# Slots laid out in blocks and placed by head group; the first tile's expanded Q made by one-hot products

**Profile.** The page is one execution under the profiler, slowest core; times in us unless marked ns, Lnnn a source line. Parts: engine busy times, 40 slices in busy tenths (PEclk is TensorE's granted clock), DMA queues, the critical chain, the costliest instruction groups (busy, mean ns, idle before and its releaser), DMA issues.

```text
span 395.9 us, 9462 instructions; the slowest of 8 cores (391.2 to 395.9 us)
## 1 busy us (share of the span) xinstructions
PE 315.0 (80%) x3952; PEld 261.0 (66%) x3952; DVE 232.1 (59%) x624; ACT 152.5 (39%) x358; POOL 30.0 (8%) x32
## 2 busy tenths in 40 slices
PE   7888391999999999967826899897875829996874
PEld 5668281899999987845725676775664626774653
DVE  5675542465445554842336888895537618986535
ACT  2333210144333343441212666566561303545660
POOL 7000000096204000000000000000000000000000
PEclk9899666899999999986577999999997578999999
DMA  7620376705022000012011000000000296000000
GB/s 159 189 105 0 86 176 137 161 2 110 2 50 61 2 2 2 2 22 60 2 38 44 2 2 3 2 2 2 2 0 0 81 159 82 2 3 2 0 2 27
DMA packets 19145, 17.65 MB, mean 45 GB/s; under 512 B 1184, under 2 KB 18080, under 8 KB 18464
## 3 DMA queue, kind: packets, MB, share of 16 engines
q1 hardware_dynamic: 19104, 17.05, 19.5%
HBM read 12.59 MB, written 4.46 MB: 43 GB/s over the span
## 4 chain that ended last, share of the span: by engine, by line
PE 61%; ACT 13%; DVE 11%; DMA 8%; issue 5%; SPq 1%; ACTq 0%; DVEq 0%
PE SB L859 10%; PE MB L961 8%; PE SB L881 8%; PE SB L830 6%; ACT PT L1084 5%; PE SB L842 4%; ACT sq L1161 4%; DMA QH<-q_scratch 3%; DMA QO<-slots_q 2%; PE TB L871 2%; PE SB L902 2%; DVE MX L1247 2%; PE SB L961 2%; PE SB L834 2%; PE SB L752 2%
## 5 line engine op out<-in xcount | busy, mean ns | idle before, releaser
L1084 ACT ACTIVATE PT<-SB 128x512 f32<-128x512 f32 x156 | 84.8, 594 | 111.1 <-PE SB L881 111.0
L1247 DVE TENSOR_REDUCE MX<-SB 128x128 bf16<-128x512 f32 (+3 forms) x122 | 100.1, 824 | 25.1 <-PE SB L830 13.0
L1255 DVE TENSOR_REDUCE NM<-TB 128x2 bf16<-128x256 bf16 (+2 forms) x83 | 38.7, 466 | 37.2 <-PE TB L871 36.9
L881 PE MATMUL SB<-negident_b,NM 128*128 128x256 bf16 (+1 forms) x372 | 49.1, 259 | 3.6 <-DVE NM L1255 3.5
L830 PE MATMUL SB<-QO,KO 128*128 128x128 bf16 x368 | 35.1, 229 | 20.7 <-DMA KO<-slots_k 8.1
L859 PE MATMUL SB<-QH,W 128*128 128x128 f32 x320 | 48.7, 290 | 0.0
L830 PEld LDWEIGHTS SB<-QO,KO 128*128 128x128 bf16 x368 | 23.4, 102 | 33.5 <-issue 20.0
L859 PEld LDWEIGHTS SB<-QH,W 128*128 128x128 f32 x320 | 41.3, 196 | 0.0
L961 PE MATMUL MB<-PT,VO 128*16 128x128 f32 x1088 | 36.5, 274 | 1.5 <-DVE xb L1409 0.6
L881 PEld LDWEIGHTS SB<-negident_b,NM 128*128 128x128 bf16 x372 | 30.9, 98 | 9.8 <-DVE NM L1255 5.9
L842 PE MATMUL SB<-QP,KP 128*128 128x64 bf16 x512 | 28.9, 196 | 8.4 <-issue 8.4
(11 more groups left out here) (212 smaller groups left out, 394.9 us busy)
## 6 DMA issues: line engine op xcount, KB each, us to landing
QH<-q_scratch SPq DMA_DIRECT2D x4, 1024.0 KB, 8.5
W<-packed_dram SPq DMA_DIRECT2D x1, 1874.0 KB, 12.6
PT<-packed_dram SPq DMA_DIRECT2D x1, 968.5 KB, 8.6
W<-packed_dram SPq DMA_DIRECT2D x1, 932.0 KB, 6.9
slots_k<-K SPq DMA_DIRECT2D x4, 192.0 KB, 5.2
slots_q<-Q SPq DMA_DIRECT2D x4, 192.0 KB, 2.9
KP<-slots_k SPq DMA_DIRECT2D x4, 192.0 KB
QP<-slots_q SPq DMA_DIRECT2D x4, 192.0 KB
```

The source lines that it names most:

```text
L881: ins = pe.matmul(dst, NM[:, r, i:i + 1].broadcast_to([P, P]), negident_b[:, :].unsqueeze(1).broadcast_to([P, reps, P]), start=False, stop ...
L1084: act.activation(probs(a, 2 * it + hg)[:, t, h0:h0 + nh, i0:i0 + ni], slots(a, r)[:, t, :, :], ACT.Exp, scale=8.0 ** -0.5).then_inc(draine ...
L1247: ins = dve.tensor_reduce(dst, src, AX.X, ALU.max)
L1255: dve.tensor_reduce(NM[:, r, 0:q], TB[:, 0:P * q].rearrange("p (q j) -> p q j", q=q), AX.X, ALU.max).then_inc(rowmax_ready, 1)
```

**Old kernel.**

- median of 3 runs: 397.1 us (396.87 to 397.19)
- profiled execution, its own time: 397.66 us
- its span on the slowest core: 395.9 us (cores 391.2 to 395.9)
- TensorE busy: 315.0 us, 80%
- VectorE busy: 232.1 us, 59%
- ScalarE busy: 152.5 us, 39%
- GpSimd busy: 30.0 us, 8%
- granted TensorE clock, mean of that core: 0.903

**Task.**

```python
x = x + attn_a(layernorm(x))        # causal, one head
x = x + bitlinear_ffn(layernorm(x))
x = x + attn_b(layernorm(x))        # POS: 16 heads of 8, scores + Q . rel_table[clip(i - j + 127, 0, 254)]
x = x + bitlinear_ffn(layernorm(x))
x = x + attn_full(layernorm(x))     # FULL: 16 heads of 4
x = x + adapters(layernorm(x))
x = x + attn_window(layernorm(x))   # WINDOW: 16 heads of 8, keys j with i - 128 <= j <= i
x = x + adapters(layernorm(x))

def scores_pos(Q, rel_table):       # part of attn_b, b h i d and i j d
    rel_emb = rel_table[clip(pos[:, None] - pos[None, :] + 127, 0, 254)]
    return einsum('bhid,ijd->bhij', Q, rel_emb)
```

**Patch.** Slot storage in DRAM becomes one tensor for each part, so that a row of heads and tokens of a part lies in one piece, and the operands in SBUF are addressed by part in the same way. `place` is split in two head groups, each with semaphores of its own, and the scores wait at the first unit of each head group for that group alone. Tile 0 of Q no longer goes through `q_out`, `qh_load` and `qh_mask`: 16 float32 products of the stored projection QF with one-hot matrices (`picks`, built by GpSimd in the space of QO) write it to PSUM, and VectorE multiplies it by the pattern on its way out. The 90 `warm` transposes ahead of POS go; the 40 ahead of WINDOW stay.

```diff
-    return [..., ("proj_v", a, p), ("place_k", a, p), ("place_q", a, p)]
+    return [..., ("proj_v", a, p), *[e for g in range(2) for what in "kq" for e in places(what, a, p)[g::2]]]
...
-    ahead[0] = ahead[0][6:] + [("qh_load", 0)]
+    ahead[0] = ahead[0][6:]
     order.some(stagger(1, *ahead))
-    order.some([("warm", WARM_UNITS[POS])] + [("relclip", n) for n in range(RELCLIP)] + [("qh_mask", 0, 0), ("qh_mask", 0, 1)])
+    order.some([("qh_make", 0, 0), ("qh_make", 0, 1)] + [("relclip", n) for n in range(RELCLIP)]
+               + [("qh_make", 1, 0), ("qh_make", 1, 1)])
...
-    slot_scratch = {(what, a): nc.dram_tensor(f"slots_{what}{a}", (SLOTS, DHEAD[a] * H, T), ...)
+    slot_scratch = {(what, a, p): nc.dram_tensor(f"slots_{what}{a}_{p}", (SLOTS, DHEAD[a] * H, P * (hi - lo)), ...)
...
-        def place(engine, what, a, p):
+        def place(engine, what, a, p, hg):
...
-            nh = H // halves_in(a)
+            half = H // halves_in(a)
+            nh = half // 2
             for u in range(halves_in(a)):
-                h0 = nh * u if what == "q" else 0
-                src = slot_scratch[what, a][:, :, cols(p)].rearrange("s (d h) t -> (s d) h t", h=H)[:, nh * u:nh * u + nh, :]
-                engine.dma_start(dst[ROWS * u:ROWS * u + SLOTS * DHEAD[a], h0:h0 + nh, cols(p)], src).then_inc(arrived[what, p], 16)
+                c = half * u + nh * hg
+                h0 = c if what == "q" else nh * hg
+                src = slot_scratch[what, a, p].rearrange("s (d h) t -> (s d) (h t)", h=H)[:, width(p) * c:width(p) * (c + nh)]
+                dst_ = of_part(dst, p)[ROWS * u:ROWS * u + SLOTS * DHEAD[a], h0:h0 + nh, :].rearrange("r h t -> r (h t)")
+                engine.dma_start(dst_, src).then_inc(arrived[what, p, hg], 16)
...
-                if (hg, q) == (0, 0):
+                if q == 0:
                     ...
-                        pe.wait_ge(arrived[what, part], 16 * landed[a])
+                        pe.wait_ge(arrived[what, part, hg], 16 * landed[a])
...
+            def qh_make(ev, hg, u):                                    # TensorE
+                take(ev)
+                pe.wait_ge(split, ev.last("proj_q", POS, 0).c["split"])
+                pe.wait_ge(picks_ready, 1)
+                for g in range(4):
+                    h = 8 * u + 4 * hg + g
+                    ins = pe.matmul(M(ev)[:, P * g:P * g + P], picks[:, h, :], QF[:, 0:P], start=True, stop=True)
+                ins.then_inc(filled, 1)
...
+            def qh_make(ev, hg, u):                                    # VectorE
+                take_in(ev)
+                h0 = 8 * u + 4 * hg
+                dve.tensor_tensor(QH[:, 0, h0:h0 + 4, :].rearrange("p h (b i) -> p (h b) i", i=IB),
+                                  M(ev).rearrange("p (n i) -> p n i", i=IB),
+                                  w("onehot").unsqueeze(1).broadcast_to([P, 4 * (P // IB), IB]), ALU.mult).then_inc(drained[ev.bank], 1)
```

More of the change, by code:

```diff
@@ L42 @@
 WARM_NORM, WARM_ROOT, WARM_TOTAL, WARM_DOWN = 25, 15, 20, 30
-WARM_UNITS = {0: 90, 2: 40}
+WARM_WINDOW = 40
 TAPS = 2
@@ L85 @@
     PREP_COLS += _cols
-FILLS = {"turnx", "turnraw", "prep_c", "a_v", "a_q", "a_k", "a_out", "proj_q", "proj_k", "proj_v", "weigh", "renorm", "unturn", "outproj",
+FILLS = {"qh_make", "turnx", "turnraw", "prep_c", "a_v", "a_q", "a_k", "a_out", "proj_q", "proj_k", "proj_v", "weigh", "renorm", "unturn", "outproj",
          "hidden", "ffn_out", "enc", "dec", "total", "base", "down", "prep_uv", "prep_pr", "prep_u"}
@@ L168, in norm, with places @@
             + [("normalise", x, p), ("turnx", p)])
+def places(what, a, p):
+    return [(f"place_{what}", a, p, hg) for hg in range(2)]
 def proj(a, p):
@@ L177, in proj @@
         return [("proj_k", a, p), ks[0], ("proj_q", a, p), ("mid", a, p), ks[1], ("low", a, p), ks[2], ("proj_v", a, p),
-                ("place_k", a, p), *qs, ("place_q", a, p), *q_out]
+                *places("k", a, p), *qs, *places("q", a, p), *q_out]
     return [("proj_k", a, p), ks[0], ("proj_q", a, p), qs[0], ("mid", a, p), *q_out, ks[1], qs[1], ("low", a, p), ks[2], qs[2],
-            ("proj_v", a, p), ("place_k", a, p), ("place_q", a, p)]
+            ("proj_v", a, p), *[e for g in range(2) for what in "kq" for e in places(what, a, p)[g::2]]]
 def ffn(x, p, made, each):
@@ L417, in in_order @@
     order.some(stagger(2, *[[("up", "xc", p)] + norm("xc", p, ("up", "xc", p)) + proj(WINDOW, p) for p in parts]))
-    order.some([("warm", WARM_UNITS[WINDOW])])
+    order.some([("warm", WARM_WINDOW)])
     attention(order, WINDOW, [out(WINDOW, "xc", "xout", p) + losses("xout", p, ("outproj", WINDOW, "xout", p)) for p in parts])
@@ L427, in build @@
     q_scratch = nc.dram_tensor("q_scratch", (NT, 8, H, P), F32, kind="Internal").ap()
-    slot_scratch = {(what, a): nc.dram_tensor(f"slots_{what}{a}", (SLOTS, DHEAD[a] * H, T), BF16, kind="Internal").ap()
-                    for what in "kq" for a in (POS, FULL, WINDOW)}
+    slot_scratch = {(what, a, p): nc.dram_tensor(f"slots_{what}{a}_{p}", (SLOTS, DHEAD[a] * H, P * (hi - lo)), BF16, kind="Internal").ap()
+                    for what in "kq" for a in (POS, FULL, WINDOW) for p, (lo, hi) in enumerate(PARTS)}
     events = in_order()
@@ L489, in build @@
         QH = sb("QH", [P, 2, H, P])
+        picks = QO[:, 0:H // 2, :].rearrange("p h t -> p (h t)").bitcast(F32).rearrange("p (h r) -> p h r", h=H)
         MX = sb("MX", [P, RING, BANK], BF16)
@@ L518, in build @@
             "prep_pool", "prep_step", "masks_ready", "idents_ready", "relclip_ready"))
-        index_step = sem("index_step")
+        index_step, picks_ready = sem("index_step"), sem("picks_ready")
         tern_ready = [sem(f"tern_ready{n}") for n in range(2)]
@@ L527, in build @@
         root_ready, normed, split, mid_ready, low_ready = (sem(n) for n in ("root_ready", "normed", "split", "mid_ready", "low_ready"))
-        spread, arrived = ({(what, p): sem(f"{what}_{name}{p}") for what in "kq" for p in range(NP)} for name in ("spread", "in"))
-        q_stored, qh_masked = [sem(f"q_stored{p}") for p in range(NP)], [sem(f"qh_masked_{n}") for n in ("dve", "pool")]
+        spread = {(what, p): sem(f"{what}_spread{p}") for what in "kq" for p in range(NP)}
+        arrived = {(what, p, hg): sem(f"{what}_in{p}_{hg}") for what in "kq" for p in range(NP) for hg in range(2)}
+        q_stored, qh_masked = [sem(f"q_stored{p}") for p in range(NP)], sem("qh_masked")
         qh_loaded = [sem(f"qh_loaded{n}") for n in range(2)]
@@ L565, in width, with of_part, at_tile @@
             return P * TILES[p]
+        def of_part(t, p):
+            n = t.shape[1]
+            flat_ = t[:, :, :].rearrange("p h t -> p (h t)")
+            return flat_[:, n * P * PARTS[p][0]:n * P * PARTS[p][1]].rearrange("p (h t) -> p h t", h=n)
+        def at_tile(t, jt):
+            p = part_of(jt)
+            c = P * (jt - PARTS[p][0])
+            return of_part(t, p)[:, :, c:c + P]
         def in_bank(ev, k, p):
@@ L612, in spread_out @@
             step_ = used[1] - used[0] if len(used) > 1 else 1
-            dst = slot_scratch[what, a][used[0]:used[-1] + 1:step_, :, cols(p)].rearrange("s r t -> r s t")
+            dst = slot_scratch[what, a, p][used[0]:used[-1] + 1:step_, :, :].rearrange("s r t -> r s t")
             engine.dma_start(dst, src[0:d_rows(a), part, cols(p)].unsqueeze(1).broadcast_to([d_rows(a), len(used), width(p)])
                              ).then_inc(spread[what, p], 16)
-        def place(engine, what, a, p):
-            if p == 0:
+        def place(engine, what, a, p, hg):
+            if p == 0 and hg == 0:
                 engine.wait_ge(prep_pool, 1 if a == POS else 2)
-            engine.wait_ge(spread[what, p], 16 * 3 * (a + 1))
+            if hg == 0:
+                engine.wait_ge(spread[what, p], 16 * 3 * (a + 1))
             dst = (KP, KO, KO)[a] if what == "k" else (QP, QO, QO)[a]
-            nh = H // halves_in(a)
+            half = H // halves_in(a)
+            nh = half // 2
             for u in range(halves_in(a)):
-                h0 = nh * u if what == "q" else 0
-                src = slot_scratch[what, a][:, :, cols(p)].rearrange("s (d h) t -> (s d) h t", h=H)[:, nh * u:nh * u + nh, :]
-                engine.dma_start(dst[ROWS * u:ROWS * u + SLOTS * DHEAD[a], h0:h0 + nh, cols(p)], src).then_inc(arrived[what, p], 16)
+                c = half * u + nh * hg
[3 more added lines that the diff above has]
+                engine.dma_start(dst_, src).then_inc(arrived[what, p, hg], 16)
         def masked(engine, it, hg):
-            engine.wait_ge(qh_loaded[it % 2], 16 * (it // 2 + 1))
+            engine.wait_ge(qh_loaded[it % 2], 16 * (it // 2 + it % 2))
             for half in range(2):
@@ L635, in masked @@
                 ins = engine.tensor_tensor(q, q, w("onehot").unsqueeze(1).broadcast_to([P, 4 * (P // IB), IB]), ALU.mult)
-            ins.then_inc(qh_masked[min(it, 1)], 1)
+            ins.then_inc(qh_masked, 1)
```

(43 more changed lines are left out.)

**Effect.** Faster: a run takes 1.1% less time than it did.

The kernel after takes 392.4 us (median of 4 runs, 390.8 to 394.1) where the kernel before takes 397.0 us beside it: a ratio of 0.9885 with a 95% interval of 0.9845 to 0.9925, or 4.6 us less (3.0 to 6.2). Forecast were 13.6 us less. Ratios and intervals leave out the few executions in which one die ran several per cent longer at a lower clock. The profiled execution took 391.8 us with a span of 390.0 us on core 5, the slowest (382.3 to 390.0).

A forecast was written before the change was run, and what follows sets the result against it. At the start of each of the three attentions TensorE stands still until a DMA lands. Savings of 7 + 1.8 + 5.5 = 14.3 us, less 0.7, give 397.1 - 13.6 = 383.5 us, range 378 to 390.

The forecast's parts named there:

- the sixteen products: Ahead of POS: the one-hot products and their masks fit in before scores start near 61 us.
- The removed load of QH: Start of POS: with tile 0's QH load gone the K path decides, and scores start near 61, 7 us earlier.
- the landing of the second part's slots: Ahead of POS: K slots issued by about 55.5 at best land after 1.7 us or somewhat more, near 57.5.
- The half placed ahead of the scores: Ahead of POS: half of the heads need 3 to 4 us to be placed where all needed 4.7.
- FULL: Start of FULL: the 4.07 us wait for its K operand falls to about 2.2, so 1.8 us less.
- WINDOW: Start of WINDOW: the 9.14 us wait for QO, mixed with second-part slots, falls to about 3.7, 5.5 us less.
- removing the warm-up ahead of POS: Ahead of POS: costs little, as the clock was 0.50 in POS's first 5 us even with the warm-up.
- a small allowance: Whole kernel: 0.7 us taken off the gain for lost slack of QH of tile 1 and for lower clocks.

**Why the gain was a third of the forecast.**

The main cause is a cost that the prediction put at nothing without a reason: it had a term for the use of the one-hot matrices (the sixteen products, which it said fit in ahead of the scores) and none for building them. They are built by a GpSimd copy at 7.6 us, 3.65 us long, and it holds VectorE in the first layer norm. Two operations on one element a partition took 3.55 us where they took 0.35 before. The first projection started 3.3 us later on the mean core (14.2 against 10.9), and when POS's first K slots were issued the delay was 4.2 us (46.3 against 42.1). The 0.9 us between the two go with a lower clock: on core 2 the mean granted clock from 5 to 35 us was 0.89 where it had been 0.94. With the copy moved to ScalarE's idle time the delay vanished (the first FFN's last products started at 35.7 us; 40.3 with the copy on GpSimd, 36.1 before), and the kernel took 387.3 us, a ratio of 0.977 to before where the change as made has 0.9885: 4.6 us. The sixteen products did fit in ahead of the scores, as predicted. The Trainium skill, page "SBUF — State Buffer", section "Who interferes with whom", says that a VectorE instruction with two inputs in SBUF contends with a GpSimd instruction that reads SBUF. The trace agrees: the operation held reads rs and nhvar, the copy reads the weights, and the two end within 0.2 us of each other.

The removed load of QH, forecast as 7 us in POS: right in kind, too large by 1.5 us. POS's first scores came 18.6 us behind the issue of its first K slots where they had come 24.1 us behind, so 5.5 us. The term that was too small is the landing of the second part's slots: estimated at about 2 us, measured at 2.2 to 4.5 us, 3.2 on the mean core; they were issued behind eight placing transfers. Behind it stands a misreading. The prediction took the slots as written at 55.58 us in the kernel before, but that is where their issue ends. The last of them, issued at 55.0 us, landed 8.3 us later (the line below), and the placing was issued then, at 63.3 us: the megabyte of QH had held the slots themselves, and the quick landing of the first part's was no guide to theirs. With the new layout and the load of QH left in they took 7.6 to 9.2 us, with the load gone 2.2 to 4.5.

```profile
slots_k<-K SPq DMA_DIRECT2D x1, 64.0 KB, 8.3
```

With the layout and the head groups alone, the load of QH left in, POS still started after 24.2 us: the gain here is the one-hot products' own. The half placed ahead of the scores took 2.8 to 3.4 us from its first issue to the scores, where the prediction had 3 to 4.

FULL, forecast as 1.8 us: measured 1.6 us (8.3 to 6.6), and on the core of the chain 4.07 to 2.25 us. This step was right, its size too.

WINDOW, forecast as 5.5 us: measured 1.9 us (14.0 to 12.1). Two steps failed. The first is the subtraction from a single row. The 9.14 us were those of one core; on all eight the placing had held the chain for 7.6 to 9.5 us, 8.2 on average, and afterwards it held it for 3.8 to 5.3 us, 4.5 on average, where 3.7 was forecast: 3.7 us less instead of 5.5. The second is that nothing ahead of the placing was expected to change. There 1.7 us were given back: the first part's slots were there 3.6 us after the last K issue where it had been 1.9. In the kernel after, a 16 KB packet of the instruction queue starts 3.7 to 4.1 us behind the issue of the first of these slots, on all eight cores, just as the last ones are written; before, it came 0.4 to 2.2 us ahead of the first, or was not near. The Trainium skill, page "Runtime: NRT & Kernel Launch", section "Instruction fetch mechanics", says that instructions come in blocks of 16 KiB over a DMA queue of the sequencer's own, mostly hidden. The trace agrees with the size. What shows here is that such a fetch can hold up the data transfers beside it.

That this fetch is what delays the slots, and not the new layout, shows when the runs are put side by side. Landing of the first part's last slots, from issue, us on the eight cores:

| slots in DRAM | 16 KB packet, behind the last K slots' issue | K's last | Q's last |
|---|---|---|---|
| old layout, kernel before | 3.5 or more ahead of it, or none | 1.7 to 1.9 | 1.6 to 1.7 |
| old layout, one-hot products alone | 1.3 to 2.2 | 1.7 to 1.9 | 3.0 to 3.7 |
| new layout, head groups alone | none near | 1.7 to 2.2 | 1.6 to 1.9 |
| new layout, kernel after | 0.5 to 1.0 | 3.2 to 3.8 | 2.9 to 3.4 |
| new layout, 160 waits more in TensorE's program: seven cores | 3.8 or more ahead of it | 1.7 to 2.2 | 1.6 to 1.8 |
| the same, the eighth core | 0.4 | 2.8 | 2.5 |

With either layout the slots that are being written when the packet comes land 0.8 to 2 us late, and the others do not; the layout itself accounts for 0.3 us at most. With the 160 waits WINDOW started after 10.5 us in place of 12.1. With the old layout and the one-hot products alone the late Q slots cost WINDOW nothing (13.8 us): the placing of Q that followed was shorter by about as much. What no run shows is the fetch moved and nothing else touched; 80 waits were too few to move it.

That removing the warm-up ahead of POS costs little was right: the mean clock of POS's first 5 us was 0.50 on six of the eight cores before (0.51 and 0.72 on the others) and 0.50 to 0.68 on seven afterwards. On the eighth it was 1.00, as told below.

The sum: +4.2 that were not in it, 1.5 too much in POS, 0.2 in FULL, 3.6 in WINDOW. Forecast were 14.3 us before a small allowance, less 9.5 leaves 4.8; the medians differ by 4.6. That the two are so near is in part luck, since the profiled executions also show 1.4 us less between POS's first scores and FULL's second K slots: 0.5 us of it at POS's start, the rest behind its last scores. The one-hot products alone show it too (131.8 us against 133.2), the layout and head groups alone do not (133.2). No forecast had it, and its cause stays open. Put as halves of the change, the layout and head groups alone gained 5.6 us (ratio 0.9858, interval 0.9825 to 0.9891), the one-hot products alone 1.4 us (0.9965, 0.9939 to 0.9991), and both together 4.6 us (0.9885, 0.9845 to 0.9925). So as made, the one-hot products added nothing that can be told from noise to what the layout and head groups had gained; with their copy out of VectorE's way they added some 3.5 us (0.9770, 0.9737 to 0.9803).

**What to carry to other kernels.**

Price the preparation of a change as well as its use: an operation put on an idle engine can stop another one, so look at what the neighbour does in those microseconds, above all where it runs a chain of tiny operations that everything waits for. Take the term to subtract from all cores and not from the slowest alone. Read the landing of a transfer and not the end of its issue: a transfer queued behind a large one can land microseconds later. And when a change alters how many instructions an engine has, look again at the DMA transfers of stages that it did not mean to touch.

**What else the runs showed.**

How long TensorE stood idle ahead of POS went with the clock of POS's first 5 us, and with a spread between the cores. In the kernel with the copy in ScalarE's idle time, two cores had an idle stretch of 2.4 and 2.8 us and kept the full clock; the six others, idle for 3.4 to 6.0 us, had 0.50 to 0.66. From POS's first scores to FULL's those two took 136.8 and 136.0 us, the others 138.6 to 141.0; their spans were 376.6 and 375.1 us, of the others 381.6 to 386.9. Past the short stretches the length does not give the clock: with 80 waits more, one core had 0.68 after 7.3 us of idle time. The first 5 us of POS of the kernel without these waits, core 5 and then core 0 (TensorE's busy time and instructions second, its clock third last):

```profile
57.62:62.62 5.00, 4.80 (x70) 4.53 (x70) 2.70 (x3) 0.00 (x0) 0.00 (x0) 1.00 0.59 167
```

```profile
61.59:66.59 5.00, 5.00 (x45) 4.79 (x46) 1.22 (x1) 0.00 (x0) 0.00 (x0) 0.56 0.46 135
```

Since the metric is that of the slowest core, this spread costs: over all its executions the mean span was 10.2 us below that of the kernel before, run beside it (381.9 against 392.1), its time 9.1 us only.

Something like the hold was there before the change as well, in small: on the core shown, a VectorE operation on two elements a partition lasted 1.72 us from 5.72 us, where the next of its kind took 0.17; it ended with GpSimd's clearing of an operand, at 7.42 us. No run took that clearing away.
